# The last residual additions of a decoder layer, made by adding transfers from GpSimd's queue

## What was changed

For chunks 0 to 2 the two tables are no longer loaded into buffers and added by VectorE. GpSimd's queue issues transfers that add the rows of the table to what lies in `x1`: first the three of the first table, then, each behind its chunk's first one, the three of the second. VectorE's `combine` waits for both and goes on with the moments. Chunk 3 keeps the loads and the additions; its loads are now the first that the sync engine issues. GpSimd now waits itself for all scatters of expert rows ahead of its transfers.

```diff
+        mem["added"] = [ctx.enter_context(nc.semaphore(f"added{q}")) for q in range(CHUNKS - 1)]
...
-        got_loaded = [[sem(f"got_loaded{i}{k}") for k in range(2)] for i in range(2)]
+        got_loaded = [sem(f"got_loaded{k}") for k in range(2)]
+        added = mem["added"]
...
+        def rows_of(k, q):
+            return y_rows[k * TOK + q * CT:k * TOK + (q + 1) * CT, :].rearrange("(t p) d -> p t d", p=P)
...
             def fetch(q):
-                wait(sp, both_in, q - 1)
                 for k in range(2):
-                    sp.dma_start(tok(got[q % 2][k]), y_rows[k * TOK + q * CT:k * TOK + (q + 1) * CT, :]
-                                 .rearrange("(t p) d -> p t d", p=P)).then_inc(got_loaded[q % 2][k], 16)
-            fetch(0)
-            fetch(1)
+                    sp.dma_start(tok(got[0][k]), rows_of(k, q)).then_inc(got_loaded[k], 16)
+            fetch(CHUNKS - 1)
             o = out.rearrange("(c p) d -> p c d", p=P)
             for q in range(CHUNKS):
-                if q + 2 < CHUNKS:
-                    fetch(q + 2)
                 sp.wait_ge(t_normed, q + 1)
...
             def combine(q):
-                dve.wait_ge(evicted, q + 1)
-                for k, done in ((0, first_in), (1, both_in)):
-                    dve.wait_ge(got_loaded[q % 2][k], 16 * (q // 2 + 1))
-                    nc.vector.tensor_tensor(four(x1, q), four(x1, q), tok(got[q % 2][k]), ALU.add).then_inc(done, 1)
-                    dve.wait_ge(done, q + 1)
+                if q < CHUNKS - 1:
+                    dve.wait_ge(added[q], 32)
+                else:
+                    dve.wait_ge(evicted, q + 1)
+                    for k, done in ((0, first_in), (1, both_in)):
+                        dve.wait_ge(got_loaded[k], 16)
+                        nc.vector.tensor_tensor(four(x1, q), four(x1, q), tok(got[0][k]), ALU.add).then_inc(done, 1)
+                        dve.wait_ge(done, 1)
                 wait(dve, t_normed, q - 1)
                 moments(lambda t: x1[:, q * CH + t, :], norm_o if q % 2 else norm_h, t_stats, t_mv, t_neg, q + 1)
...
             for b in range(NBLK):
                 send(b)
+            for i in range(YS):
+                pool.wait_ge(y_sent[i], 16 * -(-(NBLK - i) // YS))
+            pool.wait_ge(evicted, CHUNKS - 1)
+            for k in range(2):
+                for q in range(CHUNKS - 1):
+                    wait(pool, added[q], 16 * k)
+                    pool.dma_start(four(x1, q), rows_of(k, q), accum_op=ALU.add).then_inc(added[q], 16)
             for q in range(CHUNKS):
                 rsqrt(norm_o if q % 2 else norm_h, ln_eps, t_neg, t_var, t_rstd, t_bias, q + 1)
```

## What the kernel has to compute

```python
def _L0_ffn_ref(x, Wr, Wg, Wu, Wd, Wsg, Wsu, Wsd):
    shared_out = ...                               # a feed-forward that every token takes
    topk_scores, topk_idx = jax.lax.top_k(softmax(x @ Wr.T), 2)
    routed_out = ...                               # the two chosen of eight experts, weighted
    return routed_out + shared_out

x = _layernorm(x + _L0_ffn_ref(x, ...), axis=-1)
```

## Baseline

| | |
|---|---|
| median of 3 runs | 940.23 us (938.09 to 945.99) |
| the profiled execution's own time | 938.81 us |
| its span in the trace | 936.9 us |
| mean granted TensorE clock | 0.968 |
| PE / DVE / ACT / POOL busy | 89% / 75% / 49% / 66% |
| last scatter of expert rows issued | 900.13 us |
| last store of the output issued | about 933 us |

### Its profile

The page is one execution under the profiler, slowest core; times in us unless marked ns, Lnnn a source line. Parts: engine busy times, 40 slices in busy tenths (PEclk is TensorE's granted clock), DMA queues, the critical chain, the costliest instruction groups (busy, mean ns, idle before and its releaser), DMA issues. The chain is left out here.

```text
span 936.9 us, 17557 instructions
## 1 busy us (share of the span) xinstructions
PE 837.1 (89%) x5519; PEld 696.5 (74%) x5526; DVE 698.3 (75%) x1564; ACT 459.5 (49%) x1007; POOL 616.9 (66%) x781
## 2 busy tenths in 40 slices
PE   0567999999999999999999999998789988899980
PEld 0346888888888888888888888886675767799970
DVE  4976887888988888878879889886373668555556
ACT  2223545545455455545455554554444556266643
POOL 2558878878778778788787787785061178344432
PEclk9888999999999999999999999999898899999996
DMA  8553021120220220210201202322440012344454
GB/s 310 209 159 84 7 63 36 27 62 0 62 62 0 62 56 6 62 48 14 62 13 49 62 0 62 89 57 95 109 146 0 1 57 80 91 114 126 120 171 138
DMA packets 56939, 69.59 MB, mean 74 GB/s; under 512 B 5686, under 2 KB 51430, under 8 KB 56006
## 3 DMA queue, kind: packets, MB, share of 16 engines
q1 hardware_dynamic: 50342, 58.36, 22.2%
q0 software_dynamic: 3472, 9.35, 2.7%
q10 hardware_dynamic: 3088, 1.40, 0.5%
HBM read 37.61 MB, written 31.50 MB: 74 GB/s over the span
## 5 line engine op out<-in xcount | busy, mean ns | idle before, releaser
L620 PE MATMUL psum<-w_split,x_parts 128*128 128x512 f32 x1152 | 298.8, 404 | 4.6 <-PEq L196 4.4
L620 PEld LDWEIGHTS psum<-w_split,x_parts 128*128 128x128 f32 x1152 | 210.3, 191 | 43.8 <-issue 4.6
L872 POOL TENSOR_TENSOR arena<-arena,rot_s 128x256 f32<-128x256 f32 x128 | 157.7, 1251 | 70.6 <-issue 38.2
L748 ACT ACTIVATE arena<-arena 128x1024 f32<-128x1024 f32 x64 | 67.8, 1060 | 131.9 <-DVE arena L832 131.9
L883 POOL TENSOR_TENSOR stats<-stats 128x8 f32<-128x8 f32 x64 | 123.1, 1923 | 5.0
L887 POOL TENSOR_TENSOR arena<-arena,stats 128x1024 f32<-128x1024 f32 x64 | 122.2, 1910 | 5.0
L648 PE MATMUL psum<-wo,arena 128*128 128x256 f32 x512 | 121.3, 380 | 1.4 <-ACT arena L743 1.4
L728 ACT ACTIVATE arena<-psum 64x128 f32<-64x128 f32 x256 | 69.2, 270 | 68.6 <-PE psum L665 66.3
L648 PEld LDWEIGHTS psum<-wo,arena 128*128 128x128 f32 x512 | 92.3, 190 | 11.7 <-ACT arena L743 1.8
L837 DVE TENSOR_TENSOR arena<-arena,rot_c 128x1024 f32<-128x1024 f32 x64 | 78.4, 1225 | 8.5
L775 DVE TENSOR_REDUCE stats<-arena 128x8 f32<-128x1024 f32 x64 | 77.6, 1212 | 0.0
(11 more groups left out here) (273 smaller groups left out, 1680.8 us busy)
## 6 DMA issues: line engine op xcount, KB each, us to landing
routed_rows<-wds_raw SPq DMA_DIRECT2D x17, 1032.0 KB, 7.2
arena<-routed_rows SPq DMA_DIRECT2D x39, 129.0 KB
arena<-y_rows SPq DMA_DIRECT2D x8, 512.0 KB, 4.6
x<-in_x SPq DMA_DIRECT2D x1, 2048.0 KB, 7.9
arena<-in_Wq SPq DMA_DIRECT2D x1, 2048.0 KB, 15.3
wo<-in_Wo SPq DMA_DIRECT2D x1, 2048.0 KB, 22.8
arena<-in_Wlk SPq DMA_DIRECT2D x1, 2048.0 KB, 27.5
qk_bias<-in_Wlv SPq DMA_DIRECT2D x1, 2048.0 KB, 14.7
```

Source lines behind the costliest of these rows:

```text
L620: last = nc.tensor.matmul(bank[:, :], xs[:, k, :], w_split[:, i, part, k, g * GW:(g + 1) * GW], start=n == 0, stop=n == 5)
L748: nc.scalar.activation(squares, qk_b, ACT.Square).then_inc(squared, 1)
L872: last = nc.gpsimd.tensor_tensor(halves(part[:, i]), halves(src[:, i, :, 0:ROT])[:, :, ::-1, :], mem["rot_s"][:, i, :].rearrange("p (a b) ...
```

## A guess before measuring

The prediction took the last adding transfer's landing as the bound: 902.6 + 2.4 + 16.7 + 2.8 = 924.5, 3.3 us past break-even at 921.2. Weighing this doubled price more than the plain one, it forecast 942 us, range 934 to 952.

## On the chip

New time over old: 1.0072, so slower.

The changed kernel takes 947.83 us (median of 20 runs, 943.61 to 952.89) against 940.3 us (20 runs, 937.86 to 946.32): the ratio is 1.0072, with a 95% interval of 1.005 to 1.0093. It is slower, by about 6.8 us by the ratio (the medians differ by 7.5). The profiled execution took 944.63 us, its span is 942.5 us.

A forecast was written before the change was run, and what follows sets the result against it.

The forecast's parts named there:

- the prediction's sum: Landing of the last adding transfer: 902.6 + 2.4 latency + 16.7 six transfers + 2.8 plain loads = 924.5, 3.3 us past break-even 921.2.
- the doubled price: An adding transfer of 512 KB also reads its destination, so it was estimated at twice the plain 1.39 us, 2.78 us.
- Six additions, 7.4 us of VectorE, go, and all lie on the chain: Behind the last scatter, chunks 0 to 2 lose two VectorE additions of 1.24 us each, all on the chain to 923.24.
- The last adding transfer lands at 924.5: In GpSimd's queue, six adding transfers after the last scatter, with two plain loads on the same DMA engines, finish at 924.5.
- The end moves with the landing of the last adding transfer: The kernel's end follows that landing; break-even at 921.2, so landing at 924.5 is 3.3 us past it.
- landing plus 2.04 us of moments: After the last adding transfer only chunk 2's 2.04 us of VectorE moments remain before the last chunk's shared part is added.
- Issuing costs GpSimd 0.67 us: Issuing the adding transfers is cheap: a direct transfer from GpSimd's queue kept that engine 0.67 us.
- At the plain price: If adding cost no more than loading, the transfers land at 916.1, 5.1 us before break-even, gaining perhaps 3 us.
- What follows `evict` is not touched: The kernel's tail after 923.24, where VectorE can add the last chunk's shared part, stays as it was.
- The rival: Adding transfers do not overlap, each 5.2 us from issue to landing; six end at 933.8, kernel 953 us; slower by over 1%: 0.26.

## Looking back

### Why the prediction held in its range and missed in its chain

The main cause of the loss is that a transfer that adds moves at half the rate of a plain one, 195 against 375 to 392 GB/s. With the add taken out (the transfers then only overwrite) and everything else left, the tail from the last scatter of expert rows to the end shrank by 4.1 of the 6.6 us lost, from 43.4 to 39.3 us; before the change it was 36.8. Without the add the packets were larger too, but plain loads of the sync engine, in packets of the same 1 KB as the adding ones, also ran at 375 to 392 GB/s. The second cause is VectorE's program order, which keeps the last chunk's feed-forward behind the wait for chunk 0 (the first 512 tokens): with chunk 0's step moved behind that feed-forward and nothing else changed, 2.3 us came back by one trace of each kernel. Both edits together came out at the time of the kernel before, ratio 1.0002. Even then chunk 0 was complete 7.4 us later than before (15.0 against 7.6 us behind the last scatter). Its second transfer now waits for its first to land, and the last chunk's loads now go ahead of both; what either costs at the end stays open, as no run takes one of them away.

- *942 us, in 934 to 952, within 1%.* Measured 947.83 us, ratio 1.0072: inside the range and within 1%, but slower by 0.7% where 0.2% was forecast. The loss of 6.8 us is twice the 3.3 us that the prediction's sum gave at the doubled price. The range was 18 us wide, so that the time fell into it says little for the chain behind the forecast.
- *Six additions, 7.4 us of VectorE, go, and all lie on the chain.* Nearly: by the chain of waits before the change five of them, 6.2 us, lie on it. The first ran from 906.43 us, while the second load was still under way, until 907.72. The chain was also not almost wholly VectorE's: between chunk 0 and chunk 1 it went through the last chunk's feed-forward, on VectorE at 911.07 and for 1.70 us on TensorE at 911.82.
- *A transfer that adds costs twice a plain one, 2.78 us.* It held: 512 KB at 195 GB/s are 2.7 us. The Trainium skill, "DMA: Bandwidth & Descriptors", section "Rules for kernel authors", says that an accumulate reads its destination and writes it later. The half rate agrees with that, though no run separates the reading from the adding.
- *The last adding transfer lands at 924.5, 24.4 us behind the last scatter.* It held: the last one was issued at 916.45 and landed 7.4 us later, at 923.85, 24.7 us behind.
- *The end moves with the landing of the last adding transfer, so the loss is its lateness, 3.3 us.* This is the step that failed. VectorE did not wait for that landing; it waited 14.2 us for chunk 0, whose second transfer landed 19.5 us behind the last scatter, where before the second load was there after 7.6, and three VectorE steps of the last chunk's feed-forward stood behind that wait in program order. The prediction had named that feed-forward only as a limit on a gain. From there 8.3 us passed until the sums of the feed-forward were ready (920.59 to 928.93), against 5.4 before, as TensorE had been idle for 12.9 us and ran at 1.2 GHz. `evict`, VectorE's step that adds these sums, began 29.9 us behind the last scatter, where landing plus 2.04 us of moments would have made it 26.8.
- *Issuing costs GpSimd 0.67 us.* Too low: 1.27 to 2.39 us with the add, 0.75 without. GpSimd's `rsqrt` never stood behind it, and from 905 to 919 us the DMA engines were over 90% busy, so they seldom stood waiting for it; what the dearer issue costs by itself was not tried apart.
- *At the plain price the last transfer would land 16 us behind the last scatter, and some 3 us would be won.* It did not hold: with plain transfers in the old order the last one landed 18.6 us behind it, and the tail was 2.5 us longer than before the change (39.3 us); with chunk 0's step moved too it was equal (37.1 against 36.8 us). What took the place of the additions was the wait for chunk 0 and, behind it, the wait for the small norm buffers, which chunk 2 shares with chunk 0.
- *What follows `evict` is not touched.* It held: 13.7 us from there to the end before, 13.5 after.
- *The rival: additions in flight do not overlap, each costs 5.2 us, 953 us.* It did not come about. The transfers did overlap: the three transfers of the second table landed 2.6 us apart (918.57, 921.2, 923.85), though each took 7.4 to 7.7 us from its issue.

### What to carry to other kernels

Before work of an engine is handed to transfers that add, ask when the first piece is complete, not only when the last one is: here an adding transfer took twice the time of a load, and the second addition into the same place was held until the first had landed, so the first chunk came 12 us later, though its first transfer was issued at nearly the same time as the first load before (3.0 against 2.5 us behind the last scatter). An instruction order that suits one arrival time does harm at another: the same move was worth 2.3 us in one kernel and cost 2.5 in the other, so look for what stands behind the wait that grew. Work taken off an engine on the chain is worth only what the data's arrival and the next wait leave of it; here taking away 7.4 us of additions brought nothing even when the transfers did not add and the order was moved.

### What was not expected of the hardware

- An adding transfer costs GpSimd 1.27 to 2.39 us to issue, against 0.75 to 0.82 us for the same transfer without the add.
- The adding transfers went in packets of about 1 KB, 3168 for 3.15 MB, while without the add GpSimd's queue moved the same 3.15 MB in 864 packets (4336 in the whole run against 3472 in the kernel before).
- A tail of little work can pay for a long wait twice: after 12.9 us of idle TensorE the same 25 matmuls took 6.49 instead of 3.74 us at half the clock (granted 0.50 against 1.00, 1.2 against 2.4 GHz). With chunk 0's step moved behind the feed-forward that wait was gone, and the feed-forward ran at 2.4 GHz again (granted clock 1.00 from 914 to 920.6 us in that kernel).
